# A transformer block on Trainium2: the first norm's scale moved behind the products

## The edit

The first norm's tiles are only centred; the scale `rstd` is spread over a tile by GpSimd, turned by TensorE and copied by ScalarE, and multiplies the gate (a new product of VectorE) ahead of the silu, and delta of the branch; for the first chunk it is the scale operand of the silu itself. The up side stays unscaled, and the sum is multiplied with `rstd` where it is added to `X`. The near half of the first weights is rounded and split in two blocks. In the loops, the split of the third weights now stands ahead of silu and gating.

```diff
+            pool.wait_ge(rstd_ready, TILES)
+            pool.tensor_copy(scale_rows[:, :].rearrange("p (i n) -> p i n", i=TILES),
+                             rstd[:, 0:TILES].unsqueeze(2).to_broadcast([P, TILES, P])).then_inc(scale_spread, 1)
...
+            def copy_scale():
+                act.wait_ge(scale_turned, 1)
+                act.activation(scale_cols[:, :], turn_bank[0][:, T:2 * T], ACT.Copy).then_inc(scale_ready, 1)
...
-                act.wait_ge(gu_done, s + 1)
+                act.wait_ge(gate_scaled, f)
...
-                elif before > 0:
-                    silu(before)
                 if before >= 0:
                     split_third(before)
+                if before > 0 and before != BRANCH_STEP:
+                    silu(before)
                 if before >= 0 and before != BRANCH_STEP:
                     split_h(chunk_of(before))
...
+            def turn_scales():
+                pe.wait_ge(scale_spread, 1)
+                for i in range(TILES):
+                    mm = pe.transpose(turn_bank[0][:, T + i * P:T + (i + 1) * P], scale_rows[:, token_tile(i)], ident[:, :])
+                mm.then_inc(scale_turned, 1)
...
-                pe.wait_ge(gu_hi, 1)
-                first_term(0, near, 0, xT_hi, first=True)
+                for k in near:
+                    pe.wait_ge(gu_hi, k + 1)
+                    first_term(0, [k], 0, xT_hi, first=k == 0)
                 pe.wait_ge(xT_lo_ready[0], 1)
                 first_term(0, near, 0, xT_lo)
-                pe.wait_ge(first_gu_lo, 1)
-                first_term(0, near, 1, xT_hi)
+                turn_scales()
+                for k in near:
+                    pe.wait_ge(near_lo, k + 1)
+                    first_term(0, [k], 1, xT_hi)
...
-            def first_norm(p):
+            def centre(p):
                 i, k, ks, _ = FIRST[p]
-                dve.wait_ge(rstd_ready, i + 1)
                 cols = slice(k * P, (k + ks) * P)
-                dve.tensor_scalar(xhat[:, i, cols], X[:, i, cols], mean_var[:, i, 0:1], rstd[:, i:i + 1],
-                                  ALU.subtract, ALU.mult).then_inc(xhat_ready[0], 1)
+                dve.tensor_scalar(xhat[:, i, cols], X[:, i, cols], mean_var[:, i, 0:1], None,
+                                  ALU.subtract).then_inc(xhat_ready[0], 1)
+
+            def scale_gate(s):
+                f = chunk_of(s)
+                dve.wait_ge(gu_done, s + 1)
+                if f == 1:
+                    dve.wait_ge(scale_ready, 1)
+                if f >= 2:
+                    dve.wait_ge(silu_done, f - 1)
+                dve.tensor_tensor(gate[:, f % 2, :], gu_bank[s % GU_BANKS][:, 0:T], scale_cols[:, :], ALU.mult) \
+                    .then_inc(gate_scaled, 1)
...
                 stats(i, i)
-            for p in range(len(FIRST)):
-                first_norm(p)
+                for p in range(len(FIRST)):
+                    if FIRST[p][0] == i:
+                        centre(p)
+            for i in range(TILES):
+                add_eps(i)
             split_turned(0, 0)
-            half_gu_split(0, 0)
+            for k in range(2):
+                near_split(k)
...
                 elif before > 0:
-                    gated(before)
+                    scale_gate(before)
 
                 for m in POWERS_AT.get(s, []):
                     next_power(m)
...
                 if before >= 0:
                     split_third(before)
+                if before > 0 and before != BRANCH_STEP:
+                    gated(before)
                 if before >= 0 and before != BRANCH_STEP:
                     split_h(chunk_of(before))
...
-                dve.scalar_tensor_tensor(out=X[:, i, :], in0=sum_bank[i][:, :], scalar=1.0, in1=X[:, i, :],
+                dve.scalar_tensor_tensor(out=X[:, i, :], in0=sum_bank[i][:, :], scalar=rstd[:, i:i + 1], in1=X[:, i, :],
```

More of the change, by code:

```diff
@@ L42 @@
 WARM_COLUMNS = 512
-WARM_START, WARM_STATS, WARM_SCALE, WARM_NORM, WARM_TURN = 7, 2, 2, 1, 3
+WARM_START, WARM_STATS, WARM_NORM, WARM_TURN = 7, 2, 1, 4
 def block_kernel(nc, x, first, pairs, branch, thirds, q_w, q_scales, q_zeros, bias, out):
@@ L92, in block_kernel @@
         q_split = sb("q_split", [P, 2, K, H], F32R)
+        scale_rows = sb("scale_rows", [P, T], F32)
+        scale_cols = sb("scale_cols", [P, T], F32)
+        gate = sb("gate", [P, 2, T], F32)
         silu_gate = sb("silu_gate", [P, 2, T], F32)
@@ L151, in block_kernel @@
         gu_hi = sem("gu_hi")
+        near_lo = sem("near_lo")
         first_gu_lo = sem("first_gu_lo")
@@ L155, in block_kernel @@
         third_lo = sem("third_lo")
+        scale_spread = sem("scale_spread")
+        scale_turned = sem("scale_turned")
+        scale_ready = sem("scale_ready")
+        gate_scaled = sem("gate_scaled")
+        branch_scaled = sem("branch_scaled")
         gu_done = sem("gu_done")
@@ L186, in gu_hi_count @@
         def gu_hi_count(s, half=1):
-            return 2 * s + half + 1 if s < 2 else s + 3
+            return 2 * s + half + 2 if s < 2 else s + 4
         def gu_lo_count(s, half=1):
@@ L222, in load_gu @@
                     if i == GU_RAW_SLOTS:
-                        sp.wait_ge(first_gu_lo, 2)
+                        sp.wait_ge(near_lo, 2)
+                        sp.wait_ge(first_gu_lo, 1)
                     else:
@@ L305, in half_gu_hi @@
                 act.wait_ge((half_loaded, gu_loaded)[half][i], 16)
-                cols = slice(half * H, (half + 1) * H)
-                act.activation(gu_w[:, i, 0, cols], gu_raw[:, i, cols], ACT.Copy).then_inc(gu_hi, 1)
+                for k in range(2 if (i, half) == (0, 0) else 1):
+                    cols = slice(k * HALF, (k + 1) * HALF) if (i, half) == (0, 0) else slice(half * H, (half + 1) * H)
+                    act.activation(gu_w[:, i, 0, cols], gu_raw[:, i, cols], ACT.Copy).then_inc(gu_hi, 1)
             def split_gu(i):
@@ L332, in first_silu @@
                 act.wait_ge(first_tile_done, 1)
-                act.activation(silu_gate[:, 0, token_tile(0)], first_bank[0][:, 0:P], ACT.Silu) \
+                act.wait_ge(rstd_ready, TILES)
+                act.activation(silu_gate[:, 0, token_tile(0)], first_bank[0][:, 0:P], ACT.Silu, scale=rstd[:, 0:1]) \
                     .then_inc(first_silu_done, 1)
                 act.wait_ge(gu_done, 1)
-                act.activation(silu_gate[:, 0, token_tile(1)], first_bank[1][:, 0:P], ACT.Silu) \
+                act.activation(silu_gate[:, 0, token_tile(1)], first_bank[1][:, 0:P], ACT.Silu, scale=rstd[:, 1:2]) \
                     .then_inc(silu_done, 1)
+            def copy_scale():
+                act.wait_ge(scale_turned, 1)
+                act.activation(scale_cols[:, :], turn_bank[0][:, T:2 * T], ACT.Copy).then_inc(scale_ready, 1)
             def silu(s):
                 f = chunk_of(s)
-                act.wait_ge(gu_done, s + 1)
+                act.wait_ge(gate_scaled, f)
                 if f >= 2:
                     act.wait_ge(h_ready, f - 1)
-                act.activation(silu_gate[:, f % 2, :], gu_bank[s % GU_BANKS][:, 0:T], ACT.Silu) \
-                    .then_inc(silu_done, 1)
+                act.activation(silu_gate[:, f % 2, :], gate[:, f % 2, :], ACT.Silu).then_inc(silu_done, 1)
             def split_h(f):
@@ L382, in _ @@
                 half_gu_hi(1, half)
+            copy_scale()
             first_silu()
@@ L439, in first_turns @@
                 pe.wait_ge(mean_ready, 1)
-                warm_up(WARM_SCALE)
-                pe.wait_ge(rstd_ready, 1)
                 warm_up(WARM_NORM)
@@ L468, in first_gate_up @@
                 pe.wait_ge(xT_hi_ready[0][1], 1)
-                pe.wait_ge(gu_hi, 2)
+                pe.wait_ge(gu_hi, gu_hi_count(0))
                 first_term(0, far, 0, xT_hi)
@@ L474, in first_gate_up @@
                 first_term(1, near, 0, xT_lo)
-                pe.wait_ge(first_gu_lo, 2)
+                pe.wait_ge(first_gu_lo, 1)
                 first_term(0, far, 1, xT_hi, last=True).then_inc(first_tile_done, 1)
@@ L482, in turn_first_h @@
                 pe.wait_ge(h_ready, 1)
+                pe.wait_ge(scale_ready, 1)
                 for i in range(TILES):
@@ L585, in stats, with add_eps @@
                 dve.wait_ge(mean_ready, n + 1)
+            def add_eps(n):
                 dve.tensor_scalar(var_eps[:, n:n + 1], mean_var[:, n, 1:2], EPS, None, ALU.add) \
@@ L595, in split_turned, with near_split @@
                     .then_inc(xT_lo_ready[n], 1)
+            def near_split(k):
+                dve.wait_ge(gu_hi, k + 1)
+                cols = slice(k * HALF, (k + 1) * HALF)
+                dve.tensor_tensor(gu_w[:, 0, 1, cols], gu_raw[:, 0, cols], gu_w[:, 0, 0, cols].bitcast(F32),
+                                  ALU.subtract).then_inc(near_lo, 1)
             def half_gu_split(i, half):
@@ L646, in branch_delta @@
                 dve.wait_ge(point_copied, 1)
```

(7 more changed lines are left out.)

## The computation

```python
def layernorm(x, eps=1e-05):
    m, v = mean(x, -1), var(x, -1)
    return (x - m) / sqrt(v + eps)

def attn(z):                      # z: tokens x 512
    up, delta = z @ up_w.T, z @ gate_w.T - local_point
    out = up @ local_approx_output.T
    for m in range(1, 7):         # delta**m / m!, for m > 4 only where |delta| <= 2.5
        out += (up * power_m(delta)) @ fuse_weight[:, :, m - 1].T
    return out + (silu(z @ ffn_gate_w.T) * (z @ ffn_up_w.T)) @ ffn_down_w.T

x = x + attn(layernorm(x))                          # 1248 hidden columns, padded to 1280
x = x + layernorm(x) @ dequantized(w).T + bias      # 512 x 512
```

## Baseline

| what | value |
|---|---|
| time, median of 2 runs | 75.07 us (74.76 to 75.39) |
| the profiled execution: time; span of its slowest core | 74.38 us; 72.6 us |
| TensorE (PE) busy | 67.5 us, 93% of the span |
| VectorE (DVE) busy; from 25 to 40 us of the span | 55.8 us, 77%; 14.58 of 15.00 us |
| ScalarE (ACT) busy; from 25 to 40 us | 36.4 us, 50%; 11.83 of 15.00 us |
| second tile's statistics start, released by the load of `X` | 5.45 us |
| first normalizing operation; first product | 6.47 us; 8.45 us |
| split of the quantized weights ends on VectorE | 59.00 us |
| first tile of the second norm turned (PE) | 61.13 us |

### Its profile

How to read it: one execution, slowest core, us unless ns; L and a number is a source line. 1 busy time by engine, 2 the same in 40 slices (tenths; PEclk the granted TensorE clock), 3 DMA queues, 4 the chain that set the end, 5 groups by cost and what they waited for, 6 DMA issues and landing times.

```text
span 72.6 us, 1195 instructions; the slowest of 8 cores (71.8 to 72.6 us)
## 1 busy us (share of the span) xinstructions
PE 67.5 (93%) x435; PEld 58.6 (81%) x435; DVE 55.8 (77%) x103; ACT 36.4 (50%) x67; POOL 7.7 (11%) x17
## 2 busy tenths in 40 slices
PE   4983999999999999999999999999999999999950
PEld 1311799999998999898989999898888888878940
DVE  0059997859776999999989496699899997378730
ACT  5200996485559797694959292935603700304000
POOL 4024007400000000000000000000000001803600
PEclk9999999999999999999999999999999999999998
DMA  0969999999999999999999960000000000000052
GB/s 0 243 133 295 335 298 301 376 306 295 331 323 356 341 326 322 384 322 322 369 302 234 261 168 24 0 0 0 0 9 0 0 0 0 0 0 0 1 216 72
DMA packets 5189, 13.18 MB, mean 182 GB/s; under 512 B 576, under 2 KB 832, under 8 KB 5056
## 3 DMA queue, kind: packets, MB, share of 16 engines
q1 hardware_dynamic: 5184, 13.11, 57.6%
HBM read 12.59 MB, written 0.52 MB: 181 GB/s over the span
## 4 chain that ended last, share of the span: by engine, by line
PE 87%; DMA 6%; DVE 3%; SPq 1%; issue 0%
PE gu_bank L432 39%; PE sum_bank L410 32%; PE gu_bank L540 8%; DMA X<-x 6%; PE gu_bank L451 2%; PE turn_bank L417 2%; PE sum_bank L451 2%; DVE bn L582 1%; PE gu_bank L417 1%; DVE out_sb L744 1%; SPq L250 1%; DVE xhat L699 0%; PE gu_bank L425 0%; PE turn_bank L484 0%; DVE mean_var L584 0%
## 5 line engine op out<-in xcount | busy, mean ns | idle before, releaser
L432 PE MATMUL gu_bank<-xT_hi,gu_w 128*128 128x256 f32 x160 | 23.4, 280 | 0.0
L432 PEld LDWEIGHTS gu_bank<-xT_hi,gu_w 128*128 128x128 f32 x160 | 21.2, 188 | 0.6
L410 PE MATMUL sum_bank<-down_w,hT 128*128 128x512 f32 x60 | 15.4, 392 | 0.0
L432 PE MATMUL gu_bank<-xT_lo,gu_w 128*128 128x256 f32 x80 | 12.6, 279 | 0.0
L610 DVE TENSOR_TENSOR gu_w<-gu_raw,gu_w 128x1024 fp32r<-128x1024 f32 x9 | 11.0, 1221 | 1.9 <-ACT gu_w L318 1.9
L410 PEld LDWEIGHTS sum_bank<-down_w,hT 128*128 128x128 f32 x60 | 10.7, 188 | 1.9
L432 PEld LDWEIGHTS gu_bank<-xT_lo,gu_w 128*128 128x128 f32 x80 | 10.7, 188 | 0.0
L410 PE MATMUL sum_bank<-fuse_w,rT 128*128 128x512 f32 x42 | 10.1, 392 | 0.0
L318 ACT ACTIVATE gu_w<-gu_raw 128x1024 fp32r<-128x1024 f32 x9 | 9.4, 1048 | 0.0
L410 PEld LDWEIGHTS sum_bank<-fuse_w,rT 128*128 128x128 f32 x42 | 7.8, 188 | 1.6
L300 ACT ACTIVATE xT_hi<-turn_bank 128x256 fp32r<-128x256 f32 (+1 forms) x4 | 2.0, 492 | 13.0 <-PE turn_bank L417 13.0
(11 more groups left out here) (69 smaller groups left out, 75.8 us busy)
## 6 DMA issues: line engine op xcount, KB each, us to landing
gu_raw<-pairs SPq DMA_DIRECT2D x11, 512.0 KB, 11.7
third_raw<-thirds SPq DMA_DIRECT2D x11, 256.0 KB, 10.3
gu_raw<-first SPq DMA_DIRECT2D x4, 256.0 KB, 6.3
q_val<-q_w SPq DMA_DIRECT2D x1, 1024.0 KB, 11.3
gu_raw<-branch SPq DMA_DIRECT2D x1, 515.5 KB, 7.7
X<-x SPq DMA_DIRECT2D x2, 256.0 KB, 3.7
q_zero<-q_zeros SPq DMA_DIRECT2D x1, 256.0 KB, 11.9
q_scale<-q_scales SPq DMA_DIRECT2D x1, 256.0 KB, 13.2
```

The source lines that it names most:

```text
L410: mm = pe.matmul(ps, a, b, start=(first and j == 0), stop=(last and j == len(pairs) - 1))
L432: mm = pe.matmul(gu_bank[s % GU_BANKS][:, half * T:(half + 1) * T], gu_w[:, s % GU_SLOTS, part, col:col + P], xT[:, k, :], start=(first an ...
```

## A guess before measuring

The bound was taken to be the preparation loop's chain through VectorE and ScalarE, 4.65 us a turn against TensorE's 4.19. The sum was 75.07 + 9.4 = 84.5 us; with part possibly recovered, 83.5 likeliest, range 78.5 to 87.0.

## Measured

New time over old: 1.1247, so slower.

The changed kernel takes 83.88 us (83.34 to 85.65, 11 runs) where the kernel before takes 74.85 us (10 runs): a ratio of 1.1247, 95% interval 1.1194 to 1.1300, 9.0 us slower by these medians. The profiled execution took 83.68 us, with a span of 81.9 us on its slowest core.

The account below looks back on a forecast made before the run.

Parts of the forecast that it names:

- The length of a turn: VectorE's and ScalarE's preparation loop: a turn grows from 3.14 to 4.65 us, over TensorE's 4.19 us a step.
- The lag at the tenth turn: Preparation loop: VectorE never catches up with TensorE, and its lag grows to some 9 us by the tenth turn.
- How the lag reaches the end: Behind the last step: preparation of the quantized weights ends at about 69 us, not 59, and the second norm waits.
- The waits for h: TensorE's third-product steps: they first wait some 0.5 us each for h.
- The start: Centred tiles come earlier, but TensorE waits in order for the spread scales from GpSimd; nothing counted as won.
- The strongest way to the other side: Turn stays under 4.19 us as ScalarE's rounding runs ahead; time about 75.0 us; chance of within 2%: 0.13.

## Looking back

### Why the prediction was right

The main cause of the 9.0 us is the order of VectorE's and ScalarE's queues in the loop that prepares weights and h for TensorE. The change puts the scale's product, the powers and the third weights' split ahead of the product that gives h. ScalarE must round h and then the next weights behind that product, and VectorE has nothing left to do meanwhile. With all of the change kept, and only the weights split ahead of h on both engines, the kernel took 75.08 us and not 83.88; with gating (the product that gives h) moved behind the powers and the third weights' split alone, in the kernel before, it took 80.42 us and not 74.70. Order and added work are not separate sums, though. From that kernel to the whole change a turn grows from 4.33 to 4.65 us, about the 0.33 us that was forecast for the scale's product, and the time from 80.42 to 83.88: the product costs time where the chain through both engines is open, and hardly any where the order covers it (75.08).

- **The length of a turn: right.** The prediction added 1.14 us (weights' split), 0.33 (scale's product), 1.33 (power, its split, third weights) and 1.85 (h, rounding of h and of the weights) to 4.65 us. Measured: 29.13 to 33.78, 4.65 us, against 3.14 before and the 4.19 us in which TensorE's steps repeat. With gating put back ahead of the third weights' split (the powers still ahead of it) it was 4.06 us, with the order of the change alone, in the kernel before, 4.33, and with the gate and up weights split ahead of h 3.46.
- **The lag at the tenth turn, some 9 us: right, though not worked out.** The weights' split of that turn (counted from 0) began at 56.93 us and not at 47.84, 9.09 later. The prediction does not say how it came to 9, nor to the 9.4 us that its sum adds to the time before, where 9.0 were measured. A turn of 4.65 us against a step of 4.19 would give 4.6 us in ten turns, but from the first to the tenth turn TensorE's nine steps took only 33.75 us in the kernel before, since three of them contain no product with down weights, and the changed loop's nine turns took 40.50, 6.75 us more. By an estimate from the same rows the loop starts 2.1 us behind TensorE's pace, which the kernel before made up and the changed one did not, and the changed one's first turn began 0.2 us later: together 9.1 us.
- **How the lag reaches the end: right.** The split of the quantized weights was to end at about 69 us; it ended at 68.97 where it was 59.00. The second norm's first tile was turned 9.28 us later, and what follows is as long as before (11.49 and 11.47 us).
- **The waits for h, some 0.5 us at each later step: the sizes were off.** They were 3.8 us in four waits: three of 0.2 to 0.7 us, and one of 2.7 us at the last step, where two steps' products with the down weights come with no gate and up products between them. It changes nothing in the sum, which goes by the end of the preparation.
- **The start: no gain, but not by the wait that was named.** TensorE was to wait for the scales that GpSimd spreads. It did on some cores (0.5 and 0.6 us on two of eight), but on the slowest core it waited 1.0 us for the first rounded weights, and ScalarE had waited 1.85 us for their load. The products of step 1 began there at 11.84 us where the slowest core before had 11.61 (over all cores, 11.02 to 11.84 and 10.86 to 11.61). Centring without waiting for the scale is earlier (4.84 for 6.47 us), but the load of the weights then comes last there.
- **The strongest way to the other side, 75.0 us if ScalarE's rounding ran ahead and the turn stayed under 4.19 us: the right mechanism, in another kernel, with too weak a condition.** In the changed kernel the rounding stands behind h in ScalarE's queue and can't run ahead. Where it was put ahead, the turn was 3.46 us and the time 75.08 us. A turn just under 4.19 us is not enough: with gating put back ahead of the third weights' split it was 4.06 us, and the kernel took 79.57, because nine turns took 36.66 us where TensorE's nine steps took 33.75.

What is not settled is the 0.6% (0.2 to 1.1) that the kernel with the weights split first stays above the kernel before. The two TensorE transposes of the scales (0.38 us at 9.20 us of the changed kernel's span) and the later start could make it up; no run isolates them. Over the runs that the ratio compares, the middle of all cores' spans is 72.2 us before and 72.4 in that kernel, and the slowest core's span is on average 72.6 and 73.15, so more than half of the difference lies in how far the slowest core falls behind the others.

### What to carry to other kernels

Where two engines pass a tile back and forth in a loop, write down the turn's longest chain through both queues, not the busy share of either. An operation that looks free on one engine may be what covers the other one's latency, and moving it ahead of the handover puts that latency in the open. Compare such a loop with the engine that it feeds over the whole stretch, with what it starts behind, and not one turn with one step: with gating put back ahead of the third weights' split, turns of 4.06 us against steps of 4.19 still cost 6.8%. In an in-order queue, put what needs nothing from the other engine ahead of what waits for it.

### What the runs showed of the hardware

A change of order alone, with the same instructions on every engine, cost 7.9%. In the changed kernel the handover from VectorE to ScalarE is short, 31.93 to 32.38 us from the start of a 0.42 us product to the start of the operation that reads it. The chain is long because each turn strings VectorE's operations ahead of h, two such handovers and ScalarE's two roundings (of h, and for 1.04 us of the weights) in one line, not because any one of them is slow. The silu of a 128x256 float32 tile took 418 ns with its input in SBUF, the gate that VectorE has scaled, where it took 378 ns before with its input in PSUM:

```profile
L344 ACT ACTIVATE silu_gate<-gu_bank 128x256 f32<-128x256 f32 x9 | 3.4, 378 | 6.3 <-PE gu_bank L432 6.3
```
